# Chain and feed-forward block run inside the next batch's attention, with two pieces of the last kept for the final chain

## What was changed

The three loops over batches are written out. A "period" of a batch is now its 64 scores, numbered by slots t, and every other piece of work is hung behind a slot: the chain of the batch before at slots 1 to 14, the front of the next batch at 9 to 34, the feed-forward block of the batch before, cut into 24 pieces, at 37 to 62, its result at 62 and 63. Units of the batch itself stand in the first half of its period, and the first 32 units of the next batch at 38 to 62 of the period before. In the last period, which has no front, 17 of the 24 pieces are spread over slots 18 to 62; the other pieces, those of the last two slices, stand between the links of the last batch's chain. Banks: scores have two (three before); inside a period gate, hidden, the second half of V and the sums and rows of the chain share one bank, and the block's slices have one buffer (two before); behind the last period gate and hidden have a bank each and two buffers. The first high-part copies of Q and K move from VectorE to ScalarE for all batches, as the first batch had it. V is made in two halves of eight heads. The diff, cut to its core:

```diff
+
+
+        yn = place("yn", [P, DC, L], at=ut_at)
+        sg = place("sg", [P, L], at=xs_at)
+        act = place("act", [P, 1, L], at=xs_at + 2048)
+        acts = place("acts", [P, 2, 1, L], F32R, at=xs_at + 4096)
+
+
+        act2 = place("act2", [P, 2, L], at=probs_at)
+        acts2 = place("acts2", [P, 2, 2, L], F32R, at=probs_at + 4096)
+        ys2 = place("ys2", [P, 2, DC, L], F32R, at=staged_at)
+
+        late_f = place("late_f", [P, 2, 512], at=onat_at)
...
-        FFN_BANK = (3, 7)
+        FFN_BANK = (2, 3)
+        SCORE_BANK = (4, 6)
...
+        STEPS = 4 * G
+        SLOTS = [st % NPR for st in range(STEPS - 1)] + [1]
+        BEFORE_SLOT = [max(q for q in range(st - STEPS, st) if SLOTS[q] == SLOTS[st]) for st in range(STEPS)]
...
+        ORDER = []
+        for m in range(NT * NH):
+            ORDER.append(("unit", m))
+            if m == 17:
+                ORDER.append(("turn", 0))
+            elif m == 31:
+                ORDER.append(("turn", 1))
+            elif m == 49:
+                ORDER.append(("turn", 2))
+        ORDER.append(("turn", 3))
+        NENT = len(ORDER)
+        number = {e: i for i, e in enumerate(ORDER)}
+        HALF = number[("turn", 1)]
...
+        NFIRST = number[("turn", 0)] + 4
+        BEFORE = [ORDER[2 * i:2 * i + 2] for i in range(4)] + [ORDER[8:NFIRST]]
+
+        def spread(found, first, last):
+
+            n = last - first
+            return {first + i: found[len(found) * i // n:len(found) * (i + 1) // n] for i in range(n)}
+
+        def maxima_of(a, more):
+
+            if a == 0:
+                table = {t: [(0, e) for e in some] for t, some in spread(ORDER[NFIRST:NENT - 1], 0, 30).items()}
+            else:
+                table = {t: [(0, e) for e in some] for t, some in spread(ORDER[HALF + 1:NENT - 1], 4, 30).items()}
+                table[1] = [(0, ("turn", 1))]
+            table[31] = [(0, ("turn", 3))]
+            if more:
+                table.update({t: [(1, e) for e in some] for t, some in spread(ORDER[:HALF], 38, 63).items()})
+            return table
...
-        AHEAD = 2
-        IN_ATT = {4: ["moved", "xT"], 5: ["xcopy"], 6: ["xsplit"], 8: ["down"], 9: ["relu"], 11: ["up"], 12: ["resid"],
-                  13: ["squares"], 15: ["sum"], 16: ["rroot"], 17: ["rows"], 18: ["scale", "affine"], 19: ["split"],
-                  21: ["qk0"], 22: ["qksplit0"], 23: ["qk1"], 25: ["qksplit1"]}
-        for g in range(G - 1):
-            IN_ATT.setdefault(8 * g + 8, []).insert(0, f"uturn{g}")
-            IN_ATT.setdefault(8 * g + 9, []).insert(0, f"unorm{g}")
-        MID = ["bank_left", "uturn3", "outp0", "unorm3", "va0", "va1", "va2", "va3", "outp1", "vcopy0", "vcopy1", "xtwo", "before0",
-               "back_sum", "before1", "back_rows", "before2", "back_low", "gate0", "before3", "hid0", "before4"]
+        FFN = ["gate0", "hid0"]
         for f in range(1, FC):
-            MID += [f"gate{f}", f"before{2 * f + 3}", f"hid{f}", f"before{2 * f + 4}"]
-        MID += ["ffn_out", "step0", "result", "step1"]
+            FFN += [f"gate{f}", f"outc{f - 1}", f"hid{f}"]
+        FFN += [f"outc{FC - 1}"]
+
+
+        FRONT_AT = {9: ["xT"], 11: ["xcopy"], 13: ["xsplit"], 17: ["down"], 19: ["relu"], 22: ["up", "resid", "squares"],
+                    25: ["sum", "rroot"], 27: ["rows", "scale", "affine", "split"], 31: ["qk0", "qksplit0"],
+                    34: ["qk1", "qksplit1"]}
+        BACK_AT = {1: ["uturn3", "outp0", "unorm3"], 5: ["outp1"], 7: ["xtwo", "outp_left"], 11: ["back_sum"],
+                   13: ["back_rows"], 14: ["back_low"]}
+
+        def plan(back, more):
+
+            table = {}
+
+            def put(t, kind, n):
+                table.setdefault(t, []).append((kind, n))
+
+            for t, names in BACK_AT.items():
+                for n in names if back else ():
+                    put(t, "back", n)
+            if back:
+                put(3, "own", "va1")
+                put(5, "own", "vcopy1")
+            put(8, "own", "moved")
+            for g in range(G - 1):
+                put(16 * g + 17, "own", f"uturn{g}")
+                put(16 * g + 19, "own", f"unorm{g}")
+            for t, names in FRONT_AT.items():
+                for n in names if more else ():
+                    put(t, "front", n)
+            if more:
+                if back:
+                    put(36, "back", "rows_left")
+                put(36, "front", "va0")
+                put(36, "front", "vcopy0")
+            if back:
+                first, last = (37, 62) if more else (18, 62)
+                some = FFN if more else FFN[:LEFT]
+                for i, n in enumerate(some):
+                    put(first + (last - first) * i // len(some), "back", n)
+                for t, n in ((62, "ffn_out"), (63, "result")) if more else ():
+                    put(t, "back", n)
+            return table
+
+        LEFT = FFN.index("gate6")
+        ALONE = [(0, "uturn3"), (1, "gate6"), (0, "outp0"), (0, "unorm3"), (1, "outc5"), (1, "hid6"), (0, "outp1"),
+                 (0, "xtwo"), (1, "gate7"), (1, "outc6"), (0, "back_sum"), (1, "hid7"), (0, "back_rows"), (1, "outc7"),
+                 (0, "back_low"), (1, "ffn_out"), (0, "gate0"), (1, "result"), (0, "hid0")]
+        for f in range(1, FC):
+            ALONE += [(0, f"gate{f}"), (0, f"hid{f}"), (0, f"outc{f - 1}")]
+        ALONE += [(0, f"outc{FC - 1}"), (0, "ffn_out"), (0, "result")]
...
+        def hook(found, front, own, back, a, more):
+
+            for kind, n in found:
+                if kind == "front":
+                    run_stage(n, front, a + 1, False)
+                elif kind == "own":
+                    run_stage(n, own, a)
+                else:
+                    run_stage(n, back, a - 1, more)
+
+        def alone(back, b):
+            for before, n in ALONE:
+                run_stage(n, back, b - before, False if before else None)
...
-                    if t >= 3:
-                        pe.wait_ge(exp_done, 64 * b + t - 2)
-                    pe.matmul(ps[:, 4 + t % 3, :], kst[0:KALL, 4 * g + j, kt * P:(kt + 1) * P], qst[0:KALL, 4 * g + j, :],
+                    if 64 * b + t >= 2:
+                        pe.wait_ge(exp_done, 64 * b + t - 1)
+                    pe.matmul(ps[:, SCORE_BANK[t % 2], :], kst[0:KALL, 4 * g + j, kt * P:(kt + 1) * P], qst[0:KALL, 4 * g + j, :],
...
-                def s_gate(b, f):
-                    ffn_in(b, f, gw, 4, gate_ready, silu_done)
-
-                def s_hid(b, f):
-                    ffn_in(b, f, hw, 5, hid_ready, act_ready)
-                    if f >= 1:
-                        out_chunk(b, f - 1)
-
-                def s_result(b):
+                def s_gate(b, more, f):
+
+                    if f == 0 and more:
+                        pe.wait_ge(v_copied, 2 * b + 5)
+                    if more is None:
+                        ffn_in(b, f, gw, 4, gate_ready, silu_done, f)
+                    else:
+                        ffn_in(b, f, gw, 5, gate_ready, act_ready, f)
+
+                def s_hid(b, more, f):
+                    if more is None:
+                        ffn_in(b, f, hw, 5, hid_ready, act_ready, f)
+                    else:
+                        ffn_in(b, f, hw, 5, hid_ready, silu_done, f + 1)
...
-                def step(b, s, at_half=lambda h: None, found=None):
-
-                    found = entries(s) if found is None else found
-                    for j in range(4):
-                        score(b, s, j)
-                        for entry in found[j:j + 1] if j < 3 else found[3:]:
-                            maxima(b, entry)
-                        if j == 1 and s >= 1:
-                            values(b, s - 1)
-                        if j % 2:
-                            at_half(2 * s + j // 2)
...
+                def period(a):
+                    more = a < B - 1
+                    table, stages = maxima_of(a, more), plan(a >= 1, more)
+                    for t in range(4 * STEPS):
+                        s, j = divmod(t, 4)
+                        score(a, s, j)
+                        for next_, entry in table.get(t, ()):
+                            maxima(a + next_, entry)
+                        if j == 1 and 16 * a + s >= 1:
+                            values(a - (s == 0), (s - 1) % STEPS)
...
-                with pe.Fori(0, B - 1) as b:
-                    body(b, True)
-                body(B - 1, False)
+                pe.wait_ge(v_copied, 2)
+                for a in range(B):
+                    period(a)
+                values(B - 1, STEPS - 1)
+                alone(back, B - 1)
...
-                def s_hid(b, f):
+                def s_hid(b, more, f):
+                    at, hi, buf = (act2, acts2, f % 2) if more is None else (act, acts, 0)
                     dve.wait_ge(hid_ready, FC * b + f + 1)
                     dve.wait_ge(silu_done, FC * b + f + 1)
-                    if f >= 2:
```

(164 more changed lines are left out.)

260 lines of the change are left out of this document (126 added, 134 removed).

## What the kernel has to compute

```python
def layer0(x, h, Wd, bd, Wu, bu, Wdd, bdd, Wdu, bdu):      # x: 4 x 512 x 256, h: 4 x 64
    dWd = ((h @ Wdd.T + bdd) * 0.1).reshape(B, 128, D)      # weights of each batch
    dWu = ((h @ Wdu.T + bdu) * 0.1).reshape(B, D, 128)
    down = relu(einsum('bld,bnd->bln', x, Wd + dWd) + bd)
    return x + einsum('bln,bdn->bld', down, Wu + dWu) + bu

def layer1(x, t, ...):                                      # gamma, beta, alpha: (t @ w.T), one vector a batch
    x = x + a_alpha * attention(a_gamma * rmsnorm(x) + a_beta)          # 16 heads of 16, softmax over 512
    y = f_gamma * rmsnorm(x) + f_beta
    return x + f_alpha * (silu(y @ gate_w.T) * (y @ hidden_w.T) @ out_w.T + out_b)   # hidden width 1024
```

## Baseline

| what | value |
|---|---|
| median time | 600.35 us (597.62 to 600.98) |
| profiled execution, its own time | 603.03 us |
| span of that execution | 601.2 us, 7926 instructions |
| TensorE (PE) busy | 517.0 us, 86% |
| VectorE (DVE) busy | 358.6 us, 60% |
| ScalarE (ACT) busy | 246.3 us, 41% |
| GpSimd (POOL) busy | 122.3 us, 20% |
| units on TensorE (256 matmuls into the banks of the maxima) | 99.7 us busy, 422 ns each |
| mean granted clock of TensorE | 0.914 |
| chain that ended last, by engine | PE 55%, issue 18%, DVE 11%, DMA 8% |

### Profiler output for the unedited kernel

The page is one execution under the profiler, slowest core; times in us unless marked ns, Lnnn a source line. Parts: engine busy times, 40 slices in busy tenths (PEclk is TensorE's granted clock), DMA queues, the critical chain, the costliest instruction groups (busy, mean ns, idle before and its releaser), DMA issues.

```text
span 601.2 us, 7926 instructions
## 1 busy us (share of the span) xinstructions
PE 517.0 (86%) x2535; PEld 284.7 (47%) x2535; DVE 358.6 (60%) x632; ACT 246.3 (41%) x438; POOL 122.3 (20%) x112
## 2 busy tenths in 40 slices
PE   6898668489989879989898899898979998986896
PEld 4565446211334457743245577333356762213684
DVE  1454444387676667777765677786756777723322
ACT  2455525212565331155752312557613117682311
POOL 0311442330121012232300122324001220000131
PEclk9999758655899979999999699999997999998799
DMA  9998333950013840010149200100591001000001
GB/s 292 368 391 300 108 128 114 239 120 2 1 46 115 220 95 1 2 36 1 53 138 233 48 1 0 35 1 1 165 232 21 1 0 37 2 1 0 1 0 35
DMA packets 43445, 53.80 MB, mean 89 GB/s; under 512 B 5856, under 2 KB 40416, under 8 KB 41504
## 3 DMA queue, kind: packets, MB, share of 16 engines
q1 hardware_dynamic: 42768, 52.61, 29.3%
q0 software_dynamic: 576, 0.79, 0.6%
q10 hardware_dynamic: 80, 0.13, 0.1%
HBM read 37.62 MB, written 15.73 MB: 89 GB/s over the span
## 4 chain that ended last, share of the span: by engine, by line
PE 55%; issue 18%; DVE 11%; DMA 8%; POOL 3%; ACT 3%; SPq 1%; DVEq 0%; POOLq 0%; ACTq 0%
PE ps L723 11%; PE ps L646 9%; PE ps L673 7%; DVE negmax L1036 5%; PE ps L728 5%; PE ps L705 4%; PE ps L663 4%; PE ps L501 3%; DMA dd_in<-in_L_cond_Wdd 2%; PE ps L709 2%; DMA dw_scr<-dw_out 2%; PE ps L512 1%; DMA kst<-qk_scr 1%; DMA dd_in<-in_L_cond_Wdu 1%; ACT probs L828 1%
## 5 line engine op out<-in xcount | busy, mean ns | idle before, releaser
L1036 DVE TENSOR_REDUCE negmax<-ps 128x1 f32<-128x512 f32 x256 | 163.5, 684 | 63.3 <-PE ps L646 61.9
L828 ACT ACTIVATE probs<-ps 128x512 f32<-128x512 f32 x256 | 137.4, 600 | 108.4 <-PE ps L663 107.9
L646 PE MATMUL ps<-kst,qst 96*128 96x512 bf16 x256 | 99.7, 422 | 20.2 <-DVE negmax L1036 9.7
L663 PE MATMUL ps<-qst,kst 98*128 98x512 bf16 x256 | 89.2, 394 | 5.0 <-ACT probs L828 4.9
L673 PE MATMUL ps<-probs,vaug 128*32 128x512 f32 x512 | 69.9, 619 | 6.0 <-ACT probs L828 4.3
L1241 POOL TENSOR_TENSOR acts<-act,acts 128x512 fp32r<-128x512 f32 x32 | 41.1, 1284 | 131.3 <-DVE acts L1115 131.3
L834 ACT ACTIVATE sg<-ps 128x512 f32<-128x512 f32 x32 | 19.1, 597 | 114.4 <-PE ps L728 114.4
L646 PEld LDWEIGHTS ps<-kst,qst 96*128 96x128 bf16 x256 | 22.6, 102 | 77.8 <-DVE negmax L1036 50.6
L663 PEld LDWEIGHTS ps<-qst,kst 98*128 98x128 bf16 x256 | 22.1, 99 | 75.5 <-ACT probs L828 60.0
L723 PE MATMUL ps<-ys,gw 128*128 128x512 f32 x128 | 42.6, 458 | 6.0 <-ACT ys L820 6.0
L501 PE MATMUL ps<-ident,dd_in 128*128 128x128 f32 x256 | 35.8, 298 | 8.8 <-DMA dd_in<-in_L_cond_Wdd 6.7
(11 more groups left out here) (150 smaller groups left out, 648.1 us busy)
## 6 DMA issues: line engine op xcount, KB each, us to landing
dd_in<-in_L_cond_Wdu SPq DMA_DIRECT2D x8, 1024.0 KB, 8.3
dd_in<-in_L_cond_Wdd SPq DMA_DIRECT2D x7, 1024.0 KB, 7.6
qst<-qk_scr SPq DMA_DIRECT2D x8, 768.0 KB, 6.1
kst<-qk_scr SPq DMA_DIRECT2D x8, 768.0 KB, 9.0
qk_scr<-qs SPq DMA_DIRECT2D x8, 384.0 KB, 4.8
qk_scr<-ks SPq DMA_DIRECT2D x8, 384.0 KB, 5.3
xnat<-in_x SPq DMA_DIRECT2D x4, 512.0 KB, 6.7
qk_scr<-qs SPq DMA_DIRECT2D x8, 256.0 KB, 5.0
```

The lines of the kernel that those rows point to most:

```text
L646: pe.matmul(ps[:, bank, :], qst[0:KMAX, h, t * P:(t + 1) * P], kst[0:KMAX, h, :], start=True, stop=True).then_inc(max_ready, 1)
L663: pe.matmul(ps[:, 4 + t % 3, :], kst[0:KALL, 4 * g + j, kt * P:(kt + 1) * P], qst[0:KALL, 4 * g + j, :], start=True, stop=True).then_inc(s ...
L828: nc.scalar.activation(probs[:, s % NPR, j, :], ps[:, 4 + t % 3, :], ACT.Exp, scale=SCALE).then_inc(exp_done, 1)
L1036: nc.vector.tensor_reduce(negmax[:, h, t:t + 1], ps[:, bank, :], AX_X, ALU.max, negate=True).then_inc(max_read, 1)
```

## Measured

Slower: a run takes 11.3% more time than it did.

The changed kernel took 668.4 us (664.5 to 675.5, four runs) against 599.4 us before: the ratio is 1.113, 95% interval 1.106 to 1.120. It is slower by 69 us.

What follows compares the result with a forecast made beforehand. The prediction took TensorE and the handoffs around it as the bound, differently in each stage, with overlap as the gain: 600 - 27 - 12 + 2 = 563 us, 8 times in 10 between 538 and 588 us.

Steps and rivals of the forecast that it cites:

- TensorE can only approach its 107.6 us of work, so 112 us each for the middle periods: Two middle periods: TensorE keeps the same work, so each falls from 118.3 to 112 us, 12 us gained together.
- About 80 us with handoffs for the last period, from 74 us of TensorE's work: Last period, which has no front: stages overlap, so 107 us fall to about 80 us, 27 us gained.
- The first period takes in row maxima ("units") of the next batch and loses as many of its own: no change: First period: units of the next batch taken in equal its own units moved earlier, so its time does not change.
- The pieces kept for the final chain cost 2 us: Final chain: feed-forward pieces kept for it fill idle time only partly, which costs 2 us.
- The way to the other side, 607 us, one vector operation exposed for each of 65 moved pieces: In-order queues: each moved piece may expose a 684 ns vector operation on TensorE, 45 us, about 607 us; slower: 0.08.

## Review

### Why the prediction was wrong

The forecast was 563 us, faster; the kernel took 668.4 us, 11.3% slower. The main cause: the interleaving put more stops into TensorE's fixed order than it filled. In the first middle period TensorE's idle time rose from 10.8 to 28.3 us, and its busy time, for nearly the same work, from 106.6 to 117.9 us, at a granted clock of 0.88 in place of 0.97. Runs of the changed kernel show which stops: with the row maxima read from heads that lie ready, so that nothing waits for the transfer of K, it took 642.5 us, about 25 us less; with VectorE's chain and front work spread over more slots 649.7 us, about 18 us less; with the silu made a plain copy, so that ScalarE's function table stays, 652.3 us, about 15 us less. All three together took 614.4 us: these three costs explain about 53 us, over three quarters of the loss. How much of them is the lower clock behind the stops is not told apart. Where two of the waits for K were filled with matmuls, and the clock stayed at 1.00, the way from there to the next chain was only 0.5 and 1.3 us shorter.

- **TensorE can only approach its 107.6 us of work, so 112 us each for the middle periods.** That there is little to win was right: TensorE idled only 10.8 us a period. The step that failed was to take its busy time as fixed and to leave only 4.4 us for handoffs. The periods took 146.2 and 139.6 us. The first half of the next batch's K is split behind slot 31 and asked for at slot 38; the way out to memory and back (3.1 us for the last store and 8.6 us for the load, in the chain that ended last) takes longer than that, and TensorE waited 4.4 us in the first such period. The second half can be loaded only when the last score of the batch before has read the old one, and slot 4 asks for it: 9.0 us of load, 3.3 us of wait. Before, the next batch's units began behind the chain's output product, and those of the second half came last, at the end of the feed-forward block. Maxima that stood behind bursts of VectorE work cost another 9.6 us. And the work itself grew longer at the lower clock: the product with V took 1.94 us behind a wait, 1.06 us elsewhere. "TensorE: Matmul & The Clock Gate" in the Trainium skill (section "HAM oscillation") says that waits for transfers between groups of matmuls drop the engine to half its clock and that the next group starts at it; this trace agrees, since four matmuls of 512 columns took 2.15 us behind a 4.4 us wait, and 1.22 us when that wait was filled with matmuls.
- **About 80 us with handoffs for the last period, from 74 us of TensorE's work.** It took 101.9 us, against 107 before. The sum of the work was right: with all three costs out TensorE was busy 75.5 us and the period took 83.6 us; without the table loads alone it took 87.5 us. The term left out was that exponential and silu, once far apart in time, now alternate on ScalarE, and each change loads a function table for 1.283 us: 45 loads, 57.7 us. They cost time where ScalarE sets the pace, in the last period, where TensorE waited 10.3 us for exponentials; without them the middle periods were only 0.1 and 2.3 us shorter. "ScalarE: Activation LUTs" in the Trainium skill (section "What ACT_TABLE_LOAD costs") states 1283 ns for a load and 1380 ns of drain besides. The trace agrees with the first number; of the second it shows nothing, as the exponential starts 1.31 us after the silu has ended.
- **The first period takes in row maxima ("units") of the next batch and loses as many of its own: no change.** It lost none: the stretch up to the first chain holds 96 row maxima where it held 64. The 32 that the sum takes out of the last period (13 us) come back here, so the sum counted as a gain what only moved. The first chain began 20.4 us later. A wait of 7.6 us for the next batch's K lies in that stretch; with the row maxima read from ready heads the chain began 7.7 us earlier. With all three costs out it is still 12 us late, near the 13.5 us that 32 of them, at 422 ns of TensorE each before, come to as an estimate. No run took them out of the stretch, so their part is argued and not shown.
- **The pieces kept for the final chain cost 2 us.** From the last chain to the end of the span it was 55.6 us before and 56.4 us after: right, within 1.1 us.
- **The way to the other side, 607 us, one vector operation exposed for each of 65 moved pieces.** The kind was right, exposed handoffs, but the place and size were not. Among the feed-forward pieces TensorE was close to full (43.1 of 45 us between 315 and 360 us). The stops came in the first half of the period, from chain and front, and at its two ends, from the transfer of K.

With all three costs out the kernel was still 15 us slower than before (ratio 1.026). Its middle periods take 127 and 130 us, with 15.8 and 15.0 us of idle time in place of 10.8 and 10.7, and its first chain starts 12 us late. Which of the remaining handoffs make up the middle periods stays open.

### What to carry to other kernels

Before filling idle time of an engine, add up how much of it there is (here 10.8 of 117 us a period), and then follow every moved piece to what it now stands next to: in a fixed order a wait of one piece stops all that stands behind it. Check three things: whether the lead in front of a transfer's reader is still longer than the transfer, whether two functions of ScalarE now alternate and load a table each time, and whether a burst of vector work now stands ahead of a reduction that frees one of only two banks. When work moves one period ahead, look at both ends of the loop: what the last period gives away, the first one takes in. And measure what a lower clock behind a wait costs before counting on it: filling two waits with matmuls that do nothing brought back about 1 us each.

### What the runs showed of the hardware that was not expected

- A wait of 2.12 us was followed by about 6 us at the half clock (matmuls 0.43 us apart from 240.6 us on, 0.22 us again at 246.8 us). The clock also fell at 250.1 us (starts 0.40 us apart) with no wait over 0.35 us since 246.8 us, right behind 16 matmuls of one output column each that took 1.84 us. A 4.4 us wait filled with matmuls that compute nothing needed left the clock at 1.00 in place of 0.81.
- Two VectorE instructions with two operands in SBUF took 3.12 us while GpSimd ran a subtraction of 2.34 us beside them, and 0.74 us each where GpSimd was idle, in the run with the bursts spread. The slow pair stood right ahead of a reduction that TensorE waited 2.85 us for.
- 45 table loads, 57.7 us of ScalarE, cost the whole kernel about 15 us, by two executions without them: the thirteen in the last period are the ones that show. That period was 14.4 us shorter without them, and 5.6 us of that also came and went between two executions that both had them (101.9 and 96.3 us).
